# Second-pass silu from the hyperbolic tangent, another load order, and new instruction orders and banks

### Which function is being tuned?

```python
def fp4_quant_dequant(x):
    xb = x.reshape(shape[:-1] + (shape[-1] // BLOCK, BLOCK))       # BLOCK = 16
    scale = jnp.maximum(jnp.max(jnp.abs(xb), axis=-1, keepdims=True) / 6.0, 1e-12)
    xn = xb / scale
    q = _GRID[jnp.searchsorted(_MID, jnp.abs(xn))] * jnp.sign(xn) * scale
    return q.reshape(shape)
def ffn(x, w_gate, w_up, w_down):                                   # 128 -> 352 -> 128
    h = silu(fp4_linear(x, w_gate)) * fp4_linear(x, w_up)
    return fp4_linear(h, w_down)
x = x + 0.5 * ffn(layernorm(x))
x = x + attention(layernorm(x))   # 16 heads of 8, 4 key groups, l2-normed and rotated q and k, causal
x = x + 0.5 * ffn(layernorm(x))
```

### Which lines change?

In the second pass (pieces 4 to 9) ScalarE makes tanh(g/2) of the gate, and VectorE makes (tanh + 1) * g of it, which is twice the silu. The first pass keeps Silu and its product is doubled, so that the hidden row is doubled everywhere; the smallest scale is doubled and the down weights get a quarter in place of a half. The second table load for Silu is gone. Tile 0 of x loads second on SyncE's queue, and the last row of the gate weights first on ScalarE's. The centring of the output weights goes from VectorE to ScalarE, the evacuation of v and of some of the high parts of q and k from ScalarE to VectorE, and some other evacuations, divisions and products change engines. The order of every engine's list and all PSUM banks are new.

```diff
-        wo_stats, wo_mv = sb("wo_stats", 6), sb("wo_mv", 2)
+        wo_less, wo_scaled = sb("wo_less", 1), sb("wo_scaled", D)
...
+        th = sb("th", NT * FF)
...
-        s_hdiv = Signal("h_divided", "G" * 10)
+        s_hdiv = Signal("h_divided", "GGGGVGGGGG")
...
-        s_hdeq = Signal("h_quantised", "GGGVGGVGGG")
+        s_hdeq = Signal("h_quantised", "GGGGGGGGGV")
...
-        s_x0Te = Signal("x0_evacuated", "AAAA")
+        s_x0Te = Signal("x0_evacuated", "VAAA")
...
-        s_silu = Signal("silu_ready", "A" * 10)
+        s_silu = Signal("silu_ready", "AAAAVVVVVV")
+        s_th = Signal("tanh_ready", "----AAAAAA")
...
-        s_v = Signal("v_ready", "AAAA")
+        s_v = Signal("v_ready", "VVVV")
...
-        s_khi = Signal("k_high", "AAAA")
-        s_qhi = Signal("q_high", "AAAA")
-        s_klo = Signal("k_low", "VGGV")
-        s_qlo = Signal("q_low", "VVVG")
+        s_khi = Signal("k_high", "AAVV")
+        s_qhi = Signal("q_high", "AAVV")
+        s_klo = Signal("k_low", "VVVG")
+        s_qlo = Signal("q_low", "VVVV")
...
-        s_kTe = Signal("kT_evacuated", "VVVV")
-        s_qTe = Signal("qT_evacuated", "AAVV")
+        s_kTe = Signal("kT_evacuated", "AAAV")
+        s_qTe = Signal("qT_evacuated", "AVVV")
...
-                   lambda p: hq[:, start_of(p, FP):start_of(p, FP) + PIECES[p][2]], smallest=SCALE_MIN)
+                   lambda p: hq[:, start_of(p, FP):start_of(p, FP) + PIECES[p][2]], smallest=2 * SCALE_MIN)
...
             sp.dma_start(wraw[0:WP - 1, 0:FP], w_gate[0:whole, :].rearrange("(p c) k -> p (c k)", c=FC)).then_inc(l_gate, 16)
-            sp.dma_start(last_rows(wraw, 0), last_row(w_gate)).then_inc(l_gate, 16)
+            sp.dma_start(x[:, 0:D], x_in[0:P, :]).then_inc(l_x0, 16)
             sp.dma_start(xd[:, 1:NT, :], xv[:, 1:NT, :]).then_inc(l_xrest, 16)
...
-                act.dma_start(last_rows(wraw, 1), last_row(w_up)).then_inc(l_up, 16)
-                act.dma_start(x[:, 0:D], x_in[0:P, :]).then_inc(l_x0, 16)
+                act.dma_start(last_rows(wraw, 0), last_row(w_gate)).then_inc(l_gate, 16)
                 act.dma_start(wraw[0:WP - 1, FP:2 * FP],
                               w_up[0:whole, :].rearrange("(p c) k -> p (c k)", c=FC)).then_inc(l_up, 16)
+                act.dma_start(last_rows(wraw, 1), last_row(w_up)).then_inc(l_up, 16)
...
-                               scale=0.5 if n == 2 else 1.0).then_inc(s_wTe.of(n), 1)
+                               scale=0.25 if n == 2 else 1.0).then_inc(s_wTe.of(n), 1)
...
+            def wo_mean():
+
+                act.wait_ge(l_wo, 16)
+                act.activation(wo_scaled[:, :], wo_sb[:, :], ACT.Copy, scale=-1.0 / D,
+                               accum_out=wo_less[:, 0:1]).then_inc(s_womean.of(0), 1)
+
+            def centre_wo():
+                act.wait_ge(*s_womean.done(0))
+                act.activation(wo_centred[:, :], wo_sb[:, :], ACT.Identity, bias=wo_less[:, 0:1]).then_inc(s_wocent.of(0), 1)
...
+            def gate_tanh(p):
+                act.wait_ge(*s_gate.done(p))
+                act.activation(piece(th, p), bank(G_BANK[p], PIECES[p][2]), ACT.Tanh, scale=0.5).then_inc(s_th.of(p), 1)
...
-            exp(8); high_k(3); high_q(3); exp(9); exp(10); exp(11); square_x(4); exp(12); magnify(qx, 4); exp(13)
-            exp(14); exp(15); exp(16); exp(17); square_x(5); exp(18); square_x(6); exp(19); magnify(qx, 5)
-            magnify(qx, 6); load_table(2, ACT.Silu); silu(4); silu(5); evac_o(3); evac_x(6); square_x(7); silu(6)
-            magnify(qx, 7); magnify(qh, 4); magnify(qh, 5); evac_x(7); magnify(qh, 6); silu(7); silu(8); silu(9)
-            evac_h(4); evac_h(5); evac_h(6); magnify(qh, 7); magnify(qh, 8); magnify(qh, 9); evac_out(0); evac_h(7)
-            evac_h(8); evac_out(3)
+            load_weights(); load_table(0, ACT.Silu); square_x(0); magnify(qw, 0); magnify(qx, 0); evac_x0(1)
...
+            exp(1); exp(2); exp(3); exp(4); evac_k(2); exp(5); exp(6); exp(7); exp(8); exp(9); exp(10); exp(11)
+            square_x(4); square_x(5); magnify(qx, 4); magnify(qx, 5); exp(12); exp(13); exp(14); exp(15)
+            gate_tanh(4); exp(16); exp(17); exp(18); exp(19); square_x(6); magnify(qh, 4); magnify(qx, 6)
+            evac_pv(3); gate_tanh(5); evac_x(6); square_x(7); gate_tanh(6); magnify(qx, 7); evac_h(4)
+            magnify(qh, 5); evac_x(7); gate_tanh(7); evac_out(0); gate_tanh(8); magnify(qh, 6); gate_tanh(9)
+            evac_h(5); magnify(qh, 7); magnify(qh, 8); evac_h(6); magnify(qh, 9); evac_h(7); evac_h(9)
...
-                dve.tensor_tensor(piece(h, p), piece(sg, p), bank(U_BANK[p], PIECES[p][2]),
-                                  ALU.mult).then_inc(s_hid.of(p), 1)
+                dve.scalar_tensor_tensor(out=piece(h, p), in0=piece(sg, p), scalar=2.0 if s_silu.homes[p] == "A" else 1.0,
+                                         in1=bank(U_BANK[p], PIECES[p][2]), op0=ALU.mult,
+                                         op1=ALU.mult).then_inc(s_hid.of(p), 1)
+
+            def gated(p):
+
+                dve.wait_ge(*s_th.done(p))
+                dve.scalar_tensor_tensor(out=piece(sg, p), in0=piece(th, p), scalar=1.0, in1=bank(G_BANK[p], PIECES[p][2]),
+                                         op0=ALU.add, op1=ALU.mult).then_inc(s_silu.of(p), 1)
...
+            pad_weights(); make_centre(); block_max(qw, 0); block_scale(qw, 0); evac_x0(0); block_inverse(qw, 0)
+            block_max(qx, 0); block_max(qw, 1); block_scale(qx, 0); block_scale(qw, 1); block_inverse(qx, 0)
+            block_inverse(qw, 1); divide_blocks(qx, 0); round_sum(qw, 0); round_sum(qx, 0); code(qx, 0); code(qw, 0)
...
+            evac_x(5); evac_o(2); gated(4); hidden(4); block_max(qh, 4, s_exp.done(17)); block_scale(qh, 4)
+            block_inverse(qh, 4); block_max(qx, 6, s_score.done(18), s_exp.done(18)); block_scale(qx, 6)
...
+            block_max(qx, 7); block_max(qh, 5); block_scale(qx, 7); block_scale(qh, 5); block_inverse(qx, 7)
+            block_inverse(qh, 5); divide_blocks(qx, 7); gated(6); round_sum(qx, 7); code(qx, 7); hidden(6)
+            block_max(qh, 6); block_scale(qh, 6); round_sum(qh, 5); block_inverse(qh, 6); code(qh, 5); gated(7)
+            gated(8); hidden(7); block_max(qh, 7); hidden(8); block_scale(qh, 7); round_sum(qh, 6)
+            block_inverse(qh, 7); code(qh, 6); block_max(qh, 8); gated(9); block_scale(qh, 8); hidden(9)
+            block_inverse(qh, 8); block_max(qh, 9); block_scale(qh, 9); round_sum(qh, 7); block_inverse(qh, 9)
+            code(qh, 7); round_sum(qh, 8); code(qh, 8); round_sum(qh, 9); code(qh, 9); dequantise(qh, 9)
+            evac_out(1); evac_h(8); evac_out(2); evac_out(3)
 
         @block.tensor
...
+            score(18, s_th.done(4), s_silu.done(4)); score(19, s_exp.done(16)); weigh(6, s_hid.done(4)); weigh(7)
+            weigh(8); weigh(9); gate(5); transpose_pv(3); up(5); transpose_o(3); centre_x1(3); transpose_x(6)
+            centre_attended(3); gate(6, s_hid.done(5)); transpose_h(4); up(6); residual(4); attended(0); down(4)
+            transpose_x(7); keep_clock(1, 0); gate(7, s_hid.done(6)); gate(8); up(7); up(8); gate(9)
+            keep_clock(2, 1, s_xout.done(0)); transpose_h(5, s_th.done(8), s_silu.done(8))
+            residual(5, s_hid.done(8)); up(9); attended(1); down(5); transpose_h(6); residual(6, s_hid.done(9))
+            attended(2); down(6); transpose_h(7); transpose_h(8, s_hmag.done(9), s_hcode.done(9)); transpose_h(9)
```

More of the change, by code:

```diff
@@ L45, in macaron_block @@
     RING = 8
[L48 to L67, removed]
+    W_BANK = (7, 3, 0)
+    WBIG_BANK = (4, 2, 6)
+    CW_BANK = (3,)
+    X0_BANK = (6, 6, 7, 0)
+    XC_BANK = (1, 3, 1, 4, 2, 3, 6, 4)
+    XBIG_BANK = (5, 5, 0, 2, 0, 4, 2, 6)
+    X_BANK = (6, 0, 1, 2, 4, 3, 3, 4)
+    G_BANK = (1, 7, 7, 4, 2, 5, 7, 3, 4, 7)
+    U_BANK = (7, 1, 3, 7, 7, 7, 3, 2, 0, 2)
+    HBIG_BANK = (0, 2, 3, 4, 4, 5, 6, 3, 5, 7)
+    H_BANK = (6, 1, 1, 7, 2, 4, 6, 1, 7, 6)
+    D_BANK = (1, 5, 2, 3, 1, 0, 2, 5)
+    P_BANK = (7, 6, 5, 3)
+    NORM_BANK = (0, 4, 2, 5)
+    K_BANK = (0, 4, 3, 0)
+    Q_BANK = (7, 5, 2, 1)
+    SCORE_BANK = (0, 6, 0, 4, 6, 0, 6, 2, 6, 0, 4, 6, 6, 2, 0, 6, 0, 4, 2, 0)
+    PV_BANK = (3, 4, 5, 7)
+    PVT_BANK = (4, 3, 5, 3)
+    O_BANK = (2, 3, 3, 6)
     with ExitStack() as ctx:
@@ L398, in _ @@
[L398 to L402, removed]
@@ new lines, in _ @@
+            root_x(3); dequantise(qx, 1); dequantise(qx, 2); divide_blocks(qw, 2); back_x(3); dequantise(qx, 3)
+            divide_blocks(qh, 0); dequantise(qw, 2); dequantise(qh, 0); divide_blocks(qh, 1); divide_blocks(qh, 2)
+            divide_blocks(qh, 3); dequantise(qh, 1); rope_sin(0); rope_cos(0); dequantise(qh, 2); root_a(0)
+            dequantise(qh, 3); rope_sin(1); root_a(1); rope_cos(1); rotate(1); root_a(2); rope_cos(2); rope_sin(2)
+            root_a(3); rope_cos(3); hide_later(2); hide_later(3); rope_sin(3); rotate(3); hide_later(4); low_k(3)
@@ L407, in _ @@
```

(87 more changed lines are left out.)

120 lines of the change are left out of this document (23 added, 97 removed).

### Where does the old version spend its time?

How to read it: one execution, slowest core, us unless ns; L and a number is a source line. 1 busy time by engine, 2 the same in 40 slices (tenths; PEclk the granted TensorE clock), 3 DMA queues, 4 the chain that set the end, 5 groups by cost and what they waited for, 6 DMA issues and landing times.

```text
span 75.8 us, 1426 instructions; the slowest of 8 cores (74.1 to 75.8 us)
## 1 busy us (share of the span) xinstructions
PE 65.2 (86%) x401; PEld 41.6 (55%) x401; DVE 55.8 (74%) x220; ACT 52.4 (69%) x131; POOL 43.2 (57%) x93
## 2 busy tenths in 40 slices
PE   0906997899899899879997999999999998599970
PEld 0905986555467669335453273256223576499960
DVE  0330799989999999999867457576437999999820
ACT  0341467854683899999999997999799347566330
POOL 5540279888749966649488950493244047674700
PEclk9999999999999999999999999999999999999999
DMA  0497100000000000000000000000000000000021
GB/s 5 114 172 202 36 0 0 0 0 0 4 4 0 13 0 0 0 0 0 0 0 0 0 0 0 13 0 0 0 0 0 0 9 0 0 0 0 29 75 35
DMA packets 1975, 1.35 MB, mean 18 GB/s; under 512 B 320, under 2 KB 1968, under 8 KB 1968
## 3 DMA queue, kind: packets, MB, share of 16 engines
q1 hardware_dynamic: 1688, 1.02, 5.4%
q10 hardware_dynamic: 280, 0.25, 1.8%
HBM read 1.00 MB, written 0.26 MB: 17 GB/s over the span
## 4 chain that ended last, share of the span: by engine, by line
PE 47%; DVE 17%; issue 15%; POOL 14%; ACT 3%; POOLq 0%; DVEq 0%
PE psum L936 13%; PE psum L924 6%; PE psum L878 5%; PE psum L841 4%; POOL wq L329 3%; PE psum L850 3%; PE psum L832 3%; POOL rstd L336 3%; POOL xq L329 2%; PE psum L944 2%; DVE psum L548 2%; DVE h L626 2%; POOL wa L323 2%; PE psum L818 2%; PE psum L824 1%
## 5 line engine op out<-in xcount | busy, mean ns | idle before, releaser
L507 ACT ACTIVATE probs<-psum 128x1024 f32<-128x1024 f32 x20 | 19.4, 1031 | 0.6 <-PE psum L924 0.6
L778 PE MATMUL psum<-ident 128*128 128x128 f32 x46 | 9.5, 346 | 1.9 <-POOL ident L309 1.9
L336 POOL TENSOR_TENSOR rstd<-vareps,half 128x1 f32<-128x1 f32 x8 | 4.4, 549 | 11.3 <-ACT square L464 11.3
L936 PE MATMUL psum<-probs,v_sb 128*32 128x512 f32 x80 | 10.2, 601 | 0.5 <-DVE o_tok L726 0.4
L778 PEld LDWEIGHTS psum<-ident 128*128 128x128 f32 x46 | 8.4, 256 | 2.4 <-POOL ident L309 1.9
L323 POOL TENSOR_TENSOR ha<-h,hinv 128x352 f32<-128x352 f32 (+2 forms) x10 | 6.6, 667 | 4.7 <-DVE hinv L558 4.5
L391 POOL TENSOR_SCALAR_AFFINE_SELECT probs<-probs 128x1024 f32<-128x1024 f32 x6 | 6.5, 1092 | 1.4 <-ACT probs L507 1.4
L832 PE MATMUL psum<-wT,xT 128*128 128x352 f32 (+2 forms) x20 | 6.8, 430 | 0.5 <-ACT xT L432 0.4
L924 PE MATMUL psum<-qT,kT 32*128 32x512 f32 x40 | 6.5, 493 | 0.7 <-DVE kT L585 0.7
L474 ACT ACTIVATE sg<-psum 128x352 f32<-128x352 f32 (+2 forms) x10 | 3.9, 402 | 3.9 <-PE psum L832 3.9
L329 POOL TENSOR_TENSOR hq<-ht,hscale 128x352 f32<-128x352 f32 (+2 forms) x8 | 5.0, 636 | 2.2 <-DVE ht L574 2.2
(11 more groups left out here) (130 smaller groups left out, 165.7 us busy)
## 6 DMA issues: line engine op xcount, KB each, us to landing
out<-x_out SPq DMA_DIRECT2D x4, 64.0 KB, 1.6
x<-x_in SPq DMA_DIRECT2D x1, 192.0 KB, 4.4
wraw<-in_L_ffn_w_down SPq DMA_DIRECT2D x1, 176.0 KB, 5.6
wraw<-in_L_ffn_w_gate SPq DMA_DIRECT2D x1, 175.5 KB
wraw<-in_L_ffn_w_up ACTq DMA_DIRECT2D x1, 175.5 KB
wqkv_sb<-in_L_attn_w_qkv SPq DMA_DIRECT2D x1, 96.0 KB, 5.3
x<-x_in ACTq DMA_DIRECT2D x1, 64.0 KB, 4.2
wo_sb<-in_L_attn_w_o SPq DMA_DIRECT2D x1, 64.0 KB, 4.8
```

The source lines that it names most:

```text
L336: pool.tensor_tensor(rstd[:, u:u + 1], vareps[:, u:u + 1], half[:, 0:1], ALU.pow).then_inc(s_rstd.of(u), 1)
L507: act.activation(probs[:, at:at + PAIR * J * P], psum[:, first:first + PAIR * 512], ACT.Exp, scale=ATT_SCALE).then_inc(s_exp.of(n), 1)
L778: pe.matmul(bank(place, P), ident[:, :], ident[:, :], start=True, stop=True)
L936: ins = pe.matmul(bank(PV_BANK[t])[g * ROWS:(g + 1) * ROWS, :], cols(v_sb, kt * G + g, ROWS), group_probs(m, g), start=m == FIRST_STEP[t], ...
```

### How fast was the old version?

| | us |
|---|---|
| median of 3 runs (lowest, highest) | 77.06 (76.71, 77.87) |
| the profiled execution's own time | 77.48 |
| its span on the slowest core (of 74.1 to 75.8) | 75.8 |
| busy: PE, VectorE (DVE), ScalarE (ACT), GpSimd (POOL) | 65.2, 55.8, 52.4, 43.2 |

### What happened to the run time?

Run time went up by 4.0%.

The changed kernel takes 79.84 us (median of 4 runs, 79.39 to 81.09) against 76.88 us before (76.59 to 77.87): ratio 1.0397, with a 95% interval of 1.0319 to 1.0475. It is 4% slower. The forecast was 75.0 us. In this whole text medians are over all runs of a kernel, while ratios and intervals leave out its slow runs (over 1.5% above its fastest, or with one half of the chip slower at a lower clock), so the two can differ by about 1%.

What follows compares the result with a forecast made beforehand. The prediction saw no single bound: the start waits for tile 0, ScalarE is full in the exponentials, then VectorE with the second feed-forward. 77.06 - 0.86 - 1.2 = 75.0 us, between 73.2 and 77.0.

Steps and rivals of the forecast that it cites:

- Tile 0 lands about 0.86 us earlier, and nearly all of it passes on: At the start: tile 0 of x loads in an earlier slot, lands about 0.86 us earlier, nearly all reaching later stages.
- The last stage gains 1.2 us, mainly by the table load that goes: Behind the exponentials: 1.2 us gained, less than the removed table load's 1.48, since a new product follows each tanh.
- VectorE has no room in the last stage, so work must leave it: Last stage: VectorE busy 5.90 of 6 us; 2.5 to 3 us of work leave, about 1.9 of new products stay.
- The exponentials give up half a microsecond to tanh and gain as much: Among the exponentials: ScalarE gives about half a microsecond to tanh, gains about as much from evacuations of v leaving it.
- The sum: Whole kernel: 77.06 us less 0.86 at the start and 1.2 in the last stage gives 75.0 us.
- The strongest way to slower: VectorE bounds throughout, all 2.4 us of products come at the end: 78.6 us; slower by over 2% had chance 0.09.

### Why was the prediction wrong?

The main cause of the outcome is TensorE's clock, for which the forecast of 75.0 us had no term at all. In the changed kernel VectorE's list makes tile 0 wait for the up weights, ScalarE's list and TensorE's next product wait behind it, and TensorE runs out of work: in the five cores of one execution that lost their clock it was busy for 0.75 to 1.94 of the 3 us from 7 to 10 us, where the kernel before had 2.80 to 3.00. Its granted clock then falls to 0.50 for several microseconds. A mean clock under 0.99 stood in 24 of 32 cores of the changed kernel, in none of 200 before. The worst core of the profiled execution lost 3.2 us in the stages at low clock, and the time is that of the slowest of eight. With seven idle products of TensorE put into this hole and nothing else changed, the kernel took 77.74 us in place of 79.84, against 77.08 before. So at least three quarters of the 4% are lost by the low clock, and come back when the hole is filled (by the medians 0.9% is left, by the ratio of 1.001 nothing). One part of the account stays open: 1.5 of the worst core's 3.2 us belong to a second fall at 38 us, among the exponentials; four of the five low cores had none, and one core of a kernel with the hole filled and the six new products left out had one too (at 36.7 us).

The Trainium skill, "TensorE: Matmul & The Clock Gate", section "HAM oscillation — how this bites in real kernels", tells of waits for loads that throw TensorE back to half rate, in its example in every turn of a loop. The trace agrees on the wait and the half rate (in core 6 0.41 us of products at 8 to 10 us, then a clock of 0.54 at 12 to 18 us); here one wait at the start was enough.

The hole has two sources. The new load order brings tile 0 to TensorE early, at 4.0 us on average in place of 5.3, so that its work is done early; and the new lists let the next work wait for the up weights. With the old lists and the new loads the kernel took 77.85 us (ratio 1.0067; 22 of 80 cores at a low clock), with the new lists and the old loads 77.91 us (1.0006; 14 of 80). The harm is in the two together.

Point by point:

- **Tile 0 lands about 0.86 us earlier, and nearly all of it passes on.** The landing was right and even too small: 1.3 us on average. That it passes on was wrong. In the changed kernel the division of tile 0 begins at 8.36 us on average, before it was 8.32, as VectorE's list has the maximum of the up weights, which waits for their load, ahead of it. With those steps swapped the division came at 6.3 to 7.0 us, and the first hidden row still stood 7.17 us behind the up weights in the cores without delay. In the old lists the new load order does bring the division 0.56 us earlier on average, and the cores that kept their clock had a median span of 74.0 against 74.5 us; but the slowest core was one at low clock in all ten runs, and the time rose from 77.08 to 77.85 us.
- **The last stage gains 1.2 us, mainly by the table load that goes.** Wrong: the load was off the path. Leaving it out of the old kernel, with no product in its place, took 77.14 us (ratio 1.005) and the same 18.0 us behind the last exponential. That ScalarE reached the first gate only behind the load was read rightly; but the hidden row waited for the up product and VectorE's list, which ended later. The Trainium skill, "ScalarE: Activation LUTs", section "Table sets: the hidden batching unit", has exp and tanh in one set; the trace agrees, with two loads of 1283 ns in place of three, and that saved ScalarE time, not time of the kernel.
- **VectorE has no room in the last stage, so work must leave it.** Wrong in what it means: leaving out all six products, some 2.4 us of VectorE's work, shortened the last stage by 0.1 us at most. VectorE was busy, but as I read the rows its list lay beside a chain that goes from the four weighings over the last tile's division and second feed-forward, by every engine in turn. Piece 4 did come early, its hidden row at 52.2 us in place of 57.7, and the last stage went from 18.0 to 17.6 us.
- **The exponentials give up half a microsecond to tanh and gain as much.** Right: from the first to the last of them it takes 21.7 us at full clock, before 21.8.
- **The sum.** It had nothing for the stage ahead of the exponentials, which got 1.5 us longer in every core (12.8 against 11.3 us from the fourth hidden row to the first exponential), about as much as the stages before it gained. At full clock the change is worth about 0.4 us behind the start of tile 0's division, where 1.2 us were forecast. Even that is no gain of the new lists: counted from the maximum of the up weights, with the new loads in both, it is 65.2 us to the last instruction with the new lists and 65.0 with the old (cores at full clock).
- **The strongest way to slower** was put on VectorE, at 78.6 us. The time did end on that side, but by another engine, and went further.

### What carries over to other kernels?

An engine's list that is reordered must be read for the engine whose clock depends on being busy: ask after each early load what TensorE does until the next load lands, and look at the granted clock of all cores, not of one. A load that lands earlier only helps as far as the lists behind it don't wait for another load first. Work on an engine that is 90% busy is no cost of the kernel until the hidden row, or whatever comes next, is seen to start on its end; ask which of its inputs came last.

### What did the runs show of the hardware?

- The fall is a matter of single cores in one execution. In the changed kernel's profile the three cores in which the up weights' maximum began at 6.48 to 6.77 us kept the clock, the five in which it began at 7.53 to 7.97 us lost it. So the start of this maximum, which waits for the landing, differs by over a microsecond between cores. The length of one hole in TensorE's work does not tell which core falls: core 3 stood idle for 1.42 us at 6.88 us and kept its clock, core 2 for 0.94 us at 8.51 us and lost it.
- The mean over the span looks harmless: the two cores at 0.934 are 3.8 and 4.5 us behind core 3, their later landings counted.
- The clock starts at the lower level and rises at different moments, and the granted clock of the rows reads 1.00 in that time all the same. The durations tell: three transposes took 0.85 us at 9.93 us in core 6 before, and 0.55 us at 7.41 us in core 6 of the changed kernel; in core 1 with the added products the passes were slow up to 11.5 us. A late rise costs time that no mean clock shows: two cores with the new lists and the old loads lost 1.5 us on the way to the first hidden row at a reported 1.000. What made the clock fall in 5 cores of 80 with the added products stays open, and so does the one run of the kernel before with tanh and no table load in which cores 0 and 1 fell to 0.933 together.
